# Longer MLP phases with folded norm weights, later attention projections, and a four-chunk expert loop

**Profile.** The page is one execution under the profiler, slowest core; times in us unless marked ns, Lnnn a source line. Parts: engine busy times, 40 slices in busy tenths (PEclk is TensorE's granted clock), DMA queues, the critical chain, the costliest instruction groups (busy, mean ns, idle before and its releaser), DMA issues. The chain is left out here.

```text
span 7250.4 us, 179381 instructions
## 1 busy us (share of the span) xinstructions
PE 6187.3 (85%) x63491; PEld 3811.4 (53%) x63491; DVE 4766.1 (66%) x9521; ACT 3330.0 (46%) x6232; POOL 3049.3 (42%) x3036
## 2 busy tenths in 40 slices
PE   7799999998879888889887666669999999999998
PEld 2366666665446666666544222235555555555555
DVE  2476666676446666666645799966666666666666
ACT  4444444445764444444477566633333333333333
POOL 6433333331003333333300687755555555555555
PEclk7799999999989999999999888879999999999999
DMA  3100000000000000000000000000000000000000
GB/s 38 24 1 1 1 1 1 1 1 2 0 9 1 2 1 1 1 1 1 2 0 0 2 1 1 1 11 8 8 8 6 8 8 8 8 6 8 8 8 9
DMA packets 19752, 37.73 MB, mean 5 GB/s; under 512 B 6114, under 2 KB 11074, under 8 KB 18976
## 3 DMA queue, kind: packets, MB, share of 16 engines
q0 software_dynamic: 6336, 5.69, 1.1%
q1 hardware_dynamic: 12768, 22.48, 1.0%
HBM read 14.99 MB, written 13.16 MB: 4 GB/s over the span
## 5 line engine op out<-in xcount | busy, mean ns | idle before, releaser
L1695 POOL TENSOR_TENSOR moe_acc<-moe_acc,moe_scaled 128x512 f32<-128x512 f32 x816 | 1041.5, 1276 | 1111.9 <-DVE moe_scaled L1628 1080.1
L504 POOL TENSOR_TENSOR scores<-scores,rmax 128x392 f32<-128x392 f32 x768 | 648.9, 845 | 1905.4 <-DVE rmax L771 1905.4
L663 ACT ACTIVATE pt<-pt_ps 98x512 f32<-98x512 f32 x1024 | 613.0, 599 | 1485.0 <-PE pt_ps L581 1479.7
L1518 ACT ACTIVATE moe_hidden<-moe_phid,moe_b 128x512 f32<-128x512 f32 x816 | 561.5, 688 | 1349.6 <-PE moe_phid L1418 1341.0
L1429 PEld LDWEIGHTS moe_pout<-moe_w,moe_hidden 128*64 128x64 f32 x26112 | 847.9, 140 | 527.7 <-issue 292.2
L1418 PE MATMUL moe_phid<-moe_h,moe_w 64*128 64x512 f32 x3264 | 954.8, 662 | 98.6 <-issue 97.8
L1429 PE MATMUL moe_pout<-moe_w,moe_hidden 128*64 128x64 f32 x26112 | 967.3, 228 | 28.1 <-DVE moe_hidden L1622 23.6
L1628 DVE TENSOR_TENSOR moe_scaled<-moe_pout,moe_wt 128x512 f32<-128x512 f32 x816 | 557.0, 683 | 432.7 <-PE moe_pout L1429 432.7
L1622 DVE TENSOR_SCALAR moe_hidden<-moe_phid,moe_b 128x512 f32<-128x512 f32 x816 | 605.6, 742 | 351.0 <-PE moe_phid L1418 350.0
L766 DVE TENSOR_TENSOR scores<-pscore,score_bias 128x392 f32<-128x392 f32 x1024 | 577.1, 564 | 295.2 <-PE pscore L566 282.6
L566 PE MATMUL pscore<-kx,qbd 64*128 64x196 f32 x4096 | 627.2, 383 | 50.7 <-issue 37.3
(11 more groups left out here) (220 smaller groups left out, 10385.7 us busy)
## 6 DMA issues: line engine op xcount, KB each, us to landing
fused_out<-moe_result SPq DMA_DIRECT2D x102, 126.0 KB
txt_rows<-in_tables,txt_ids POOLq DMA_INDIRECT x198, 3.3
patches<-in_patches SPq DMA_DIRECT2D x16, 196.0 KB, 3.3
score_bias<-in_amask SPq DMA_DIRECT2D x2, 784.0 KB
moe_w<-in_w SPq DMA_DIRECT2D x1, 1024.0 KB, 4.8
attn_w<-in_attn_w SPq DMA_DIRECT2D x2, 320.0 KB
moe_w<-in_w SPq DMA_DIRECT2D x1, 512.0 KB, 5.2
scores<-in_relbias SPq DMA_DIRECT2D x2, 196.0 KB
```

The source lines that it names most:

```text
L504: nc.gpsimd.tensor_tensor(scores[:, w % 4, :, :], scores[:, w % 4, :, :], rmax[:, w % 4, :].unsqueeze(2).broadcast_to([P, NH, WIN]), ALU.s ...
L663: nc.scalar.activation(pt[:, v % 2, :, :].rearrange("p g q -> p (g q)"), pt_ps[0:2 * WIN, :], ACT.Exp).then_inc(pt_out, 1)
L1518: nc.scalar.activation(hidden[:, e % 2, 0, :], phid[:, i % 3, 0:N], ACT.Relu, bias=b1[:, e:e + 1]).then_inc(hidden_act, 1)
L1695: nc.gpsimd.tensor_tensor(acc[:, buf, :, :], acc[:, buf, :, :], scaled[:, e % 2, :, :], ALU.add).then_inc(acc_out, 1)
```

**Starting point.**

- median of 3 runs: 7245.1 us (7213.42 to 7247.79)
- profiled execution: 7252.19 us, its span 7250.4 us
- TensorE (PE) busy: 6187.3 us, 85%
- VectorE (DVE) busy: 4766.1 us, 66%
- ScalarE (ACT) busy: 3330.0 us, 46%
- GpSimd (POOL) busy: 3049.3 us, 42%
- TensorE weight loads (PEld, overlap PE): 3811.4 us, 53%
- granted TensorE clock, whole span: 0.93

**Reference program.**

```python
for i, shift in enumerate((0, SHIFT)):            # the two blocks
    t = _swin_block(t, p, shift, rpi, amask)
...
# in _swin_block, after h = the attention of the normalized x, 7x7 windows, 8 heads of 8 channels
x = shortcut + h.reshape(B, H * W, C)
y = _layernorm(x, p['n2g'], p['n2b'])
y = jax.nn.gelu(y @ p['w1'].T + p['b1'], approximate=False)     # 64 -> 256
return x + y @ p['w2'].T + p['b2']                              # 256 -> 64
...
# the experts, on x = layernorm of the stream
topk_vals, topk_idx = jax.lax.top_k(x @ gate_w + gate_b, 2)
topk_w = jax.nn.softmax(topk_vals, axis=-1)
h = jax.nn.relu(jnp.einsum('bsh,ehf->bsef', x, w1) + b1)        # 16 experts, 64 -> 128
expert_out = jnp.einsum('bsef,efh->bseh', h, w2) + b2           # 128 -> 64
sel = jnp.take_along_axis(expert_out, topk_idx[:, :, :, None], axis=2)
y = x + jnp.sum(topk_w[..., None] * sel, axis=2)                # then a last layernorm
```

**Change tried.** In attention, the k and q projections of the next strip come at the end of window 4, after the turns (transposes) and the AV products, instead of before them; the second half of the values moves from window 2 to 3 (its consumer on VectorE from 3 to 4), the second output turn from 4 to 5, its evacuation from 5 to 6, and the output projection with its evacuation from 6 to 7. In the MLP, the norm's gain is multiplied into the up weights and its shift into the GELU bias once per layer, so the normalized strip goes into the matmul as it is; the fp32r split (two copies and two subtractions per strip on VectorE) and the gain/shift pass on ScalarE are gone, an up projection is one float32 matmul over 64 rows, a phase is 16 strips (two pairs) long, and the down result has two PSUM banks. In the experts, a loop iteration holds four chunks, and the gate matmul moves from e = 3 to e = 4.

```diff
 # attention, TensorE
-                if w == 4:
-                    pe.wait_ge(hn_out, at(n, 1, 1))
-                    nc.tensor.matmul(pb[:, 0:N], weights[:, 1, :], hn[:, :, 0, :], start=True, stop=True).then_inc(k_mm, 1)
-                    nc.tensor.matmul(pa[:, 0:N], weights[:, 0, :], hn[:, :, 0, :], start=True, stop=True).then_inc(q_mm, 1)
...
+            def project(n):
+
+                pe.wait_ge(hn_out, at(n, 1, 1))
+                nc.tensor.matmul(pb[:, 0:N], weights[:, 1, :], hn[:, :, 0, :], start=True, stop=True).then_inc(k_mm, 1)
+                nc.tensor.matmul(pa[:, 0:N], weights[:, 0, :], hn[:, :, 0, :], start=True, stop=True).then_inc(q_mm, 1)
...
-                    if w == 2:
+                    if w == 3:
                         pe.wait_ge(ofm_act, at(n - 1, 2, 1))
                         pe.wait_ge(ofm_dve, at(n - 1, 2, 1))
                         values(n, 1, pf)
...
                     done.then_inc(av_mm, 1)
-                if not first and w in (0, HALF):
+                if last is False and w == 4:
+                    project(n + 1)
+                if not first and w in (0, HALF + 1):
...
-                if w == 6 and not first:
+                if w == W - 1 and not first:
                     pe.wait_ge(ofm_act, at(n - 1, 2, 2))
                     pe.wait_ge(ofm_dve, at(n - 1, 2, 2))
                     nc.tensor.matmul(pf[:, 0:N], weights[:, 3, :], ofm[:, :, :].rearrange("p w k -> p (w k)"),
 # attention, ScalarE and VectorE
-                if not first and w in (1, HALF + 1):
+                if not first and w in (1, HALF + 2):
...
-                if not first and w == 6:
+                if not first and w == W - 1:
                     act.wait_ge(proj_mm, at(n - 1, 1, 1))
...
-                if last is not None and w in (0, 3):
-                    values(n, buf, w // 3)
+                if last is not None and w in (0, 4):
+                    values(n, buf, w // 4)
 # MLP (S = 2 * K = 16 strips), TensorE
-                        nc.tensor.matmul(pup[:, i, 0:N], upparts[:, 0, cols], parts[:, s, b, :],
-                                         start=True, stop=False)
-                        nc.tensor.matmul(pup[:, i, 0:N], upparts[:, 1, cols], parts[:, s, b, :],
-                                         start=False, stop=True).then_inc(up_mm, 1)
+                        rows = slice(C * b, C * b + C)
+                        nc.tensor.matmul(pup[:, 2 * half + b, 0:N], upg[rows, P * half:P * half + P], hn[rows, s, :],
+                                         start=True, stop=True).then_inc(up_mm, 1)
...
-                pe.wait_ge(stream_out, at(p, K, c))
+                pe.wait_ge(stream_out, at(t, S, c - 1))
 # MLP, ScalarE
-            with act.Fori(0, PAIRS) as p:
+            with act.Fori(0, PAIRS // 2) as t:
...
-                        nc.scalar.activation(hn[:, c % 2, :], normed[:, c % 2, :], ACT.Identity,
-                                             bias=kit.col(f"n2b{layer}"), scale=kit.col(f"n2g{layer}")).then_inc(hn_out, 1)
 # MLP, VectorE
+            nc.vector.tensor_scalar(upg[:, :], up[:, :], kit.col(f"n2g{layer}"), None, ALU.mult).then_inc(upg_out, 1)
...
-                            nc.vector.tensor_copy(parts[half, c, b, :], hn[half, c % 2, :]).then_inc(hi_out, 1)
-                        dve.wait_ge(hi_out, at(p, 2 * K, 2 * c + 2))
-                        for b in (0, 1):
-                            half, other = slice(C * b, C * b + C), slice(C - C * b, P - C * b)
-                            nc.vector.tensor_tensor(parts[other, c, b, :], hn[half, c % 2, :],
-                                                    parts[half, c, b, :].bitcast(F32), ALU.subtract).then_inc(lo_out, 1)
...
+                for c in range(S):
+                    dve.wait_ge(rstd_out, at(t, S, c + 1))
+                    if c == 0:
+                        dve.wait_ge(up_mm, at(t, 4 * S, 0))
+                    nc.vector.tensor_tensor(hn[:, c, :], pcen[:, c % 4, 0:N], rstd[:, c % 2, :], ALU.mult).then_inc(hn_out, 1)
 # experts
-            with eng.Fori(0, (CHUNKS - 3) // 2) as t:
-                body(2 * t + 1, 1, False, 2, t)
-                body(2 * t + 2, 0, False, 2, t)
+            with eng.Fori(0, (CHUNKS - 3) // 4) as t:
+                for k in (0, 1):
+                    body(4 * t + 2 * k + 1, 1, False, 2, 2 * t + k)
+                    body(4 * t + 2 * k + 2, 0, False, 2, 2 * t + k)
...
-                if e == 3:
+                if e == 4:
                     gate(j, buf)
```

More of the change, by code:

```diff
@@ L619, in _ @@
             for w in range(W):
+                if w == 5:
+                    project(0)
                 ahead(0, w)
@@ L792, in mlp @@
     N, K = STRIP, STRIPS
+    S = 2 * K
     with ExitStack() as ctx:
@@ L797, in mlp, with strip @@
         sems = lambda names: [sem(n) for n in names.split()]
-        up = sb("up", [P, 4 * C])
+        up, upg = sb("up", [P, 4 * C]), sb("upg", [P, 4 * C])
         down = sb("down", [P, 2, C])
[L800 to L805, removed]
+        b1 = sb("b1", [P, 2])
+        sq, logv, rstd = (sb(n, [P, 2, N]) for n in ("sq", "logv", "rstd"))
+        hn = sb("hn", [P, S, N])
         gel = sb("gel", [P, 2, 4, N])
-        pcen, pvar, pdown = ps("pcen", 4, 512), ps("pvar", 2, 512), ps("pdown", 512)
+        pcen, pvar, pdown = ps("pcen", 4, 512), ps("pvar", 2, 512), ps("pdown", 2, 512)
         pup = pcen
[L810 to L813, removed]
+        weights_in, shift_mm, upg_out, b1_out = sems("weights_in shift_mm upg_out b1_out")
+        cen_mm, var_mm, up_mm, down_mm = sems("cen_mm var_mm up_mm down_mm")
+        sq_out, logv_out, rstd_out, gelu_out, hn_out, stream_out = sems("sq_out logv_out rstd_out gelu_out hn_out stream_out")
         block = ctx.enter_context(nc.Block())
+        def strip(t, s):
+            return kit.stream[:, bass.ds(2 * t + s // K, 1), s % K * N:(s % K + 1) * N].rearrange("p a n -> p (a n)")
         @block.sync
@@ L824, in _ @@
             pe.wait_ge(weights_in, 32)
[L825 to L835, removed]
+            for half in (0, 1):
+                nc.tensor.matmul(pdown[:, 0, half:half + 1], up[0:C, P * half:P * half + P],
+                                 kit.cols[0:C, CI[f"n2b{layer}"]:CI[f"n2b{layer}"] + 1], start=True, stop=True).then_inc(shift_mm, 1)
@@ L836, in variance, with center @@
+            pe.wait_ge(upg_out, 1)
+            pe.wait_ge(b1_out, 2)
+            def center(t, s):
+                pe.wait_ge(hn_out, at(t, S, s - 3))
+                nc.tensor.matmul(pcen[:, s % 4, 0:N], kit.center[:, :], strip(t, s), start=True, stop=True).then_inc(cen_mm, 1)
+            def variance(t, c):
+                pe.wait_ge(sq_out, at(t, S, c + 1))
+                pe.wait_ge(logv_out, at(t, S, c - 1))
                 nc.tensor.matmul(pvar[:, c % 2, 0:N], kit.average[:, :], sq[:, c % 2, :],
@@ L837, in variance, with go_up @@
                                  start=True, stop=True).then_inc(var_mm, 1)
-            def go_up(p, s):
-                pe.wait_ge(hi_out, at(p, 2 * K, 2 * s + 2))
-                pe.wait_ge(lo_out, at(p, 2 * K, 2 * s + 2))
+            def go_up(t, s):
                 for half in (0, 1):
+                    pe.wait_ge(gelu_out, at(t, 4 * S, 4 * (s - 1) + 2 * half + 2))
                     for b in (0, 1):
-                        i = 2 * half + b
-                        pe.wait_ge(gelu_out, at(p, 4 * K, 4 * (s - 1) + i + 1))
-                        cols = slice(P * half, P * half + P)
-                        nc.tensor.matmul(pup[:, i, 0:N], upparts[:, 0, cols], parts[:, s, b, :],
-                                         start=True, stop=False)
-                        nc.tensor.matmul(pup[:, i, 0:N], upparts[:, 1, cols], parts[:, s, b, :],
-                                         start=False, stop=True).then_inc(up_mm, 1)
@@ L853, in go_down @@
-            def go_down(p, c):
-                pe.wait_ge(stream_out, at(p, K, c))
+                        rows = slice(C * b, C * b + C)
+                        nc.tensor.matmul(pup[:, 2 * half + b, 0:N], upg[rows, P * half:P * half + P], hn[rows, s, :],
+                                         start=True, stop=True).then_inc(up_mm, 1)
+            def go_down(t, c):
+                pe.wait_ge(stream_out, at(t, S, c - 1))
                 for half in (0, 1):
-                    pe.wait_ge(gelu_out, at(p, 4 * K, 4 * c + 2 * half + 2))
+                    pe.wait_ge(gelu_out, at(t, 4 * S, 4 * c + 2 * half + 2))
@@ L857, in go_down, with turn @@
                     for b in (0, 1):
-                        done = nc.tensor.matmul(pdown[C * b:C * b + C, 0:N], down[:, half, :], gel[:, c % 2, 2 * half + b, :],
-                                                start=(half == 0), stop=(half == 1))
+                        done = nc.tensor.matmul(pdown[C * b:C * b + C, c % 2, 0:N], down[:, half, :],
```

(78 more changed lines are left out.)

**After the run.** Change in run time: -6.6%.

The kernel after takes 6760.3 us (median of 3 runs, 6752.2 to 6768.7) against 7245.1 us before: ratio 0.934, 95% interval 0.930 to 0.939. That is 485 us less, where 298 us were forecast, with a range from 6840 to 7100 us for the time.

A forecast was written before the change was run, and what follows sets the result against it. TensorE was taken to bound all three changed stages; gains of 110 us (MLP), 80 us (attention), 78 us (expert seams) and 30 us (gate) sum to 298 us, giving 6950 us, range 6840 to 7100 us.

The forecast's parts named there:

- the expert gate: Experts: the gate's wait for h, 53 us over 51 chunks, was counted as 30 us because VectorE is nearly full behind it.
- the fold of the MLP: MLP norm phase: ScalarE loses its gain and shift pass, VectorE the split, TensorE then sets the pace; 70 us gained.
- the seams of the expert loop: Experts: 12 of 24 loop seams go, at 6.5 us each, 78 us gained.
- attention, half of the waits counted: Attention: waits for hn and ofm, at most 166 us, counted as 80 us because the wait for src should grow.
- slower float32 up projections: MLP up phase: four row-halved float32 matmuls replace eight fp32r ones, taken as about equal, 10 us worse.
- the longer phases: MLP: eight of sixteen phase changes go, at 6.3 us of TensorE waiting each, 50 us gained.
- half-clock work: Experts: at each loop seam TensorE loses 2.5 us or more at the 1.2 GHz level, besides about 3.9 us idle.

**Why the prediction was wrong.**

The direction was right: TensorE is the busiest engine of the three stages, and of the 492 us between the two traces 405 are time in which it had stood still. By stage 171 us lie in attention, 150 in the MLP, 151 in the experts and 22 in the embedding. The forecast's sum, 298 us, was 187 us short of the measured 485. Attention and the expert gate were cut for losses that didn't come; the fold of the MLP and the seams of the expert loop were priced too low.

**The main step that failed: attention, half of the waits counted.** The waits of TensorE for the normalized strip (hn) and for the turned output (ofm) were priced at 166 us and only 80 us were counted, because the output projection moves a window later and GpSimd's add to the stream and its copy of the next strip were to come later too, so that TensorE would wait for that copy (src). The attention layers lost 171 us: the waits for hn and ofm, 174 us in the two layers, fell to 4 us, and the wait for src, which was to grow, went from 9.5 to 6.2 us in the first block and from 37.0 to 34.5 us in the second. The reason stands in GpSimd's queue. The kernel before and then the one after, at a slot's end (timeline: start, us, engine, line, operation, in brackets the idle time before it; L616 and L620 are the output projection):

```profile
1062.32 0.93 PE L616 MATMUL pf<-ofm,attn_w 128*128 128x392 f32 x2
1063.28 0.59 ACT L679 ACTIVATE res<-pf,cols 128x392 f32<-128x392 f32 x1 [0.32 <-PE pf L616]
...
1065.17 0.84 POOL L504 TENSOR_TENSOR scores<-scores,rmax 128x392 f32<-128x392 f32 x1 [2.60 <-DVE rmax L771]
1065.97 1.02 POOL L513 TENSOR_TENSOR stream<-res,stream 128x392 f32 x1
1066.93 0.85 POOL L490 COPY src<-stream 128x392 f32 x1
1067.92 0.92 PE L542 MATMUL pa<-src,center 128*128 128x392 f32 x2 [0.41 <-POOL src L490]
```

```profile
984.19 0.93 PE L620 MATMUL pf<-ofm,attn_w 128*128 128x392 f32 x2
984.88 0.84 POOL L504 TENSOR_TENSOR scores<-scores,rmax 128x392 f32<-128x392 f32 x1 [1.95 <-DVE rmax L777]
985.15 0.59 ACT L685 ACTIVATE res<-pf,cols 128x392 f32<-128x392 f32 x1 [0.81 <-PE pf L620]
986.03 1.03 POOL L513 TENSOR_TENSOR stream<-res,stream 128x392 f32 x1 [0.31 <-ACT res L685]
987.00 0.92 POOL L490 COPY src<-stream 128x392 f32 x1
988.06 0.92 PE L542 MATMUL pa<-src,center 128*128 128x392 f32 x2 [0.36 <-POOL src L490]
```

Before, the projected output (res) was ready at 1063.87, and the add started at 1065.97: it stood 2.1 us in GpSimd's queue behind the last window's subtraction (L504), which waits for VectorE's maximum. The projection had that much slack. After, it is ready at 985.74, 0.02 us after the subtraction ends, and the add waits 0.31 us. In this slot the later projection used up the slack and no more. With the output side moved (second values, second output turn and output projection, each a window later) and nothing else, the layers lost 193 us with src's wait at 6.2 and 34.4 us.

**The change removes hn's wait in two ways, and the forecast saw one.** It gave that gain to the projections' new place behind turns and AV. There they do hide the wait: moved alone, they gave 132 us. But about two thirds of the wait came from VectorE's order: VectorE evacuated the second values (0.68 us) ahead of making hn. With those two swapped and nothing else changed, TensorE's wait for hn fell from 58.7 to 21.4 us in the first block and the layers lost 85 us; with the second values moved a window later on both engines, their 1.12 us of matmuls also fill TensorE's time, and the wait was gone (1.9 us, one strip) with the projections in their old place. So the two parts overlap: 132 and 193 us alone, 171 us together. No run shows the projections' move adding anything to the other part; that both together came out 22 us below the output side alone is for the most part TensorE's busy time in the first block (1314.9 against 1295.2 us, clock 0.96 against 0.97). Unchanged instructions there varied by 13 us between kernels (1299.6 to 1312.2 us), so no more is read into it.

**MLP: the fold was priced by ScalarE's lost pass, while VectorE set the pace.** The fold was put at 70 us by ScalarE's lost pass of 0.706 us a strip, less 10 us for slower float32 up projections, and the longer phases at 50 us; 150 us were measured. With the fold and the old phases the layers lost 111 us, with the longer phases 39 us more. So the fold, 60 us against 111, is the term that was too small. Over the whole norm phase before, no engine looks full (TensorE 14.7, VectorE 17.1, ScalarE 18.1 of 24.3 us), because in its first 10.7 us VectorE has only 4.2 us of work. In the steady part behind them VectorE goes from one instruction straight into the next, and a strip takes 2.44 us (timeline of VectorE before; then windows of three strips before and of eight after, columns: length, PE, PEld, DVE, ACT, POOL busy, clock, DMA share, GB/s):

```profile
1801.47 0.56 DVE L930 TENSOR_TENSOR normed_m<-pcen_m,rstd_m 128x392 f32<-128x392 f32 x1
1801.96 0.74 DVE L939 CAST parts_m<-hn_m 64x392 fp32r<-64x392 f32 x2
1802.73 1.15 DVE L943 TENSOR_TENSOR parts_m<-hn_m,parts_m 64x392 fp32r<-64x392 f32 x2
1803.91 0.56 DVE L930 TENSOR_TENSOR normed_m<-pcen_m,rstd_m 128x392 f32<-128x392 f32 x1
```

```profile
1799.03:1806.36 7.33, 2.48 (x6) 0.97 (x6) 6.94 (x16) 6.35 (x12) 0.00 (x0) 1.00 0.00 0
1728.59:1741.55 12.96, 12.01 (x33) 5.19 (x33) 4.54 (x8) 11.60 (x25) 0.00 (x0) 1.00 0.00 1
```

The split (L939 and L943) is 1.89 of these 2.44 us. Without it a strip takes 12.96 / 8 = 1.62 us, and TensorE is at 12.01 of 12.96 us, so that TensorE nearly sets the pace after, as forecast; 0.82 us x 128 strips is 105 us. Part of this is, seen from TensorE, its wait at each change to the up phase, which the fold cut from 7.0 to 2.3 us; the forecast had counted that wait for the longer phases alone. No run took out the split or ScalarE's pass by itself; that the split is what counted is read from the traces. The up projections cost little extra: over all up phases 3.03 against 2.97 us a strip, 7 us where 10 were allowed for. Eight float32 instructions over 64 rows take 1.59 us per strip, while one 128-row float32 matmul of that width takes 0.82 to 0.94 us, so four such would take over 3.2: the two row halves run side by side. The Trainium skill, "TensorE: Matmul & The Clock Gate", section "Why this matters for your kernels", says that matmuls with few rows in distinct row groups run concurrently; this trace agrees (1.59 us against over 3.2).

**Experts: seam and gate both undersized.** A loop seam was put at 6.5 us; the loop of four chunks alone gave 98.8 us for 12 seams, 8.2 us each, of which 59.8 us (97.8 - 38.0) is idle time and 39 us TensorE's busy time, for the same instructions at a higher mean clock (0.97 against 0.95). So the idle part was priced too low, 3.9 us against 59.8 / 12 = 5.0. It is more than 12 times the old 4.25 us because the 11 seams that are left also became cheaper (38.0 / 11 = 3.5 us). Whether the 2.5 us for half-clock work were too low as well stays open: 39 / 12 is 3.3 us, but TensorE's busy time among kernels with the old loop and the old gate (2217.1 to 2243.8 us) allows 2.2 to 4.4. The gate was halved to 30 us because VectorE looked nearly full behind it; moved alone it cut TensorE's wait for the normalized input h from 54.7 to 2.6 us and the stage by 64.7 us, and on top of the loop it gave 52.6 us. TensorE's wait for VectorE's share of the ReLU stayed, 23.6 and 23.7 us, so VectorE took nothing back. On the seam itself, the Trainium skill, "Runtime: NRT & Kernel Launch", section "Instruction fetch mechanics", says that a taken branch out of the fetched window stops the engine until its instructions are fetched; the trace shows 3.5 to 4.3 us of idle TensorE per seam with no engine that released it, which agrees, but no run here isolates the fetch.

**22 us lie in the embedding, which the change doesn't touch.** It has the same instructions in every kernel and took either 295.3 to 296.2 us or 273.7 to 273.9 us. Its window in the kernel before and then in the one after (columns as in the MLP's windows above):

```profile
0.00:296.00 296.00, 216.35 (x395) 81.93 (x395) 104.26 (x165) 139.22 (x262) 185.38 (x203) 0.75 0.31 32
```

```profile
0.00:274.00 274.00, 189.26 (x395) 73.34 (x395) 103.30 (x165) 139.21 (x262) 185.99 (x203) 0.80 0.34 35
```

Of the engines' busy times only TensorE's differs by more than 1 us, at a mean clock of 0.75 against 0.80. Kernels that left the expert loop and the MLP alone showed either length, so it is not read as an effect of an edit; what decides it stays open. The repeated times of one kernel spread as widely (7031.1 to 7073.2 us with the output side alone, whose traced execution took 7037.7 and had the short embedding), so a difference between executions is possible; no kernel was traced twice to show it.

**What to carry to other kernels.**

Before a price is halved because a result comes later, look at what its consumer's queue does just ahead of it: the add to the stream had 2.1 us of slack behind another instruction. When an engine waits for a result, look one instruction back on the engine that makes it; an evacuation that nobody was waiting for stood in front, and swapping the two gave two thirds of the wait's removal. Waits that two edits both remove must not be added. And a short phase is priced by the engine that is full in its steady part: averaged over the phase VectorE looked free (17.1 of 24.3 us), while in the steady part it had 6.94 of 7.33 us and set the pace.

**What the hardware showed that was not expected.**

A loop seam costs TensorE twice: 3.3 to 4.5 us of idle time on average, and more busy time in the work next to it. At one seam of the kernel before TensorE stood still for 3.9 us, and a window of 5 us right behind (5925 to 5930 us) had a granted clock of 0.50, the 1.2 GHz level. With 12 seams fewer TensorE was busy for 39 us less, 3.3 us a seam (2.2 to 4.4 by the spread among kernels with the old loop). The idle part is not a constant: the same expert loop of two chunks showed 94.0 to 102.6 us of issue waits over 23 seams in five programs, and 75.9 us in a sixth in which the MLP alone was changed and whose expert stage was 35 us shorter than in the kernel before (2410.4 against 2445.3). What sets it was not tried.
